# Spectral mixing between two image passes: repacked first-layer weights, second layer by pairs of frequencies

**Trace summary.** How to read it: one execution, slowest core, us unless ns; L and a number is a source line. 1 busy time by engine, 2 the same in 40 slices (tenths; PEclk the granted TensorE clock), 3 DMA queues, 4 the chain that set the end, 5 groups by cost and what they waited for, 6 DMA issues and landing times.

```text
span 1195.3 us, 23710 instructions
## 1 busy us (share of the span) xinstructions
PE 997.6 (83%) x9050; PEld 581.2 (49%) x9050; DVE 736.6 (62%) x1289; ACT 294.5 (25%) x592; POOL 9.5 (1%) x6
## 2 busy tenths in 40 slices
PE   5799999999995969998999987788778777887770
PEld 1144444443353959998555544444444444444340
DVE  2988989899893054452777765465555644654460
ACT  1244434344352024442121211112111011111000
POOL 0000000000000010000000000000000000000000
PEclk9999999999996969997898988878879768778875
DMA  9999999999947035550599999999999999999997
GB/s 383 403 383 403 383 376 418 386 396 416 381 205 158 3 104 162 167 163 1 207 401 424 423 427 427 426 427 424 423 418 377 427 405 399 427 409 403 424 411 320
DMA packets 89669, 410.07 MB, mean 343 GB/s; under 512 B 7200, under 2 KB 42144, under 8 KB 42400
## 3 DMA queue, kind: packets, MB, share of 16 engines
q1 hardware_dynamic: 89632, 409.54, 85.6%
HBM read 275.29 MB, written 134.22 MB: 343 GB/s over the span
## 4 chain that ended last, share of the span: by engine, by line
DMA 52%; PE 24%; DVE 14%; SPq 5%; issue 2%; ACT 0%; DVEq 0%
DMA out<-ring 34%; DMA ring<-in_x 16%; DVE arena L808 11%; PE banks L539 6%; PE banks L598 4%; SPq L295 3%; PE banks L522 3%; PE banks L493 3%; PE banks L584 2%; PE banks L370 2%; DMA arena<-in_L_conv_w_imag 2%; SPq L337 2%; DVE ring L994 1%; PE banks L386 1%; PE banks L528 1%
## 5 line engine op out<-in xcount | busy, mean ns | idle before, releaser
L994 DVE TENSOR_TENSOR ring<-ring,banks 128x512 f32<-128x512 f32 x512 | 321.6, 683 | 261.3 <-DMA ring<-in_x 147.0
L598 PE MATMUL banks<-z,back 64*128 64x512 f32 x1024 | 354.7, 750 | 104.4 <-DVE ring L994 93.3
L808 DVE BATCH_NORM_STATS2 arena<-ring 128x6 f32<-128x512 f32 x512 | 305.3, 679 | 45.5 <-DMA ring<-in_x 45.5
L370 PE MATMUL banks<-ring,early 128*34 128x512 f32 x1024 | 243.6, 603 | 28.5 <-DMA ring<-in_x 28.4
L598 PEld LDWEIGHTS banks<-z,back 64*128 64x128 f32 x1024 | 139.9, 220 | 185.7 <-DVE ring L994 135.6
L584 PEld LDWEIGHTS banks<-back,qs 64*34 64x34 f32 x4096 | 133.2, 118 | 109.1 <-issue 108.2
L766 ACT COPY z<-banks 128x512 f32<-128x512 f32 x128 | 75.0, 586 | 435.6 <-PE banks L584 435.6
L584 PE MATMUL banks<-back,qs 64*34 64x64 f32 x4096 | 153.3, 231 | 0.6 <-ACT qs L758 0.6
L370 PEld LDWEIGHTS banks<-ring,early 128*34 128x34 f32 x1024 | 64.7, 112 | 152.4 <-issue 106.3
L641 ACT COPY arena<-banks 98x512 f32<-98x512 f32 x128 | 73.7, 589 | 149.6 <-PE banks L370 149.6
L539 PE MATMUL banks<-arena 128*64 128x64 f32 (+3 forms) x1088 | 70.1, 223 | 0.0
(11 more groups left out here) (92 smaller groups left out, 369.2 us busy)
## 6 DMA issues: line engine op xcount, KB each, us to landing
ring<-in_x SPq DMA_DIRECT2D x240, 1024.0 KB, 15.3
out<-ring SPq DMA_DIRECT2D x128, 1024.0 KB, 20.6
arena<-in_L_conv_kernel_re SPq DMA_DIRECT2D x34, 256.0 KB, 2.9
arena<-in_L_conv_kernel_im SPq DMA_DIRECT2D x34, 256.0 KB, 3.2
arena<-in_L_conv_w_real SPq DMA_DIRECT2D x1, 2304.0 KB, 15.5
arena<-in_L_conv_w_imag SPq DMA_DIRECT2D x1, 2304.0 KB, 25.9
early<-in_early_c SPq DMA_DIRECT2D x1, 710.0 KB, 11.8
back<-in_back_c SPq DMA_DIRECT2D x1, 256.0 KB, 24.5
```

The lines of the kernel that those rows point to most:

```text
L370: last = nc.tensor.matmul(banks[half * HALF:half * HALF + HB, t % 4], row_basis[:, ht], xs[:, t // 2, ht, half, (t % 2) * WT:(t % 2 + 1) * ...
L598: nc.tensor.matmul(banks[:, 4 + t % 4, :], inverse_basis("rows", half, ht * P, P), zv[half * HALF:half * HALF + KROWS, j % 2, w_at:w_at + ...
L808: last = nc.vector.bn_stats(bnv[:, hf, g, :], xpos[:, hf, g])
L994: v.tensor_tensor(dst, dst, banks[:, 4 + t % 4, :].rearrange("p (w c) -> p w c", c=C), ALU.add).then_inc(added, 1)
```

**Timings so far.**

| what | value |
|---|---|
| median of 3 runs | 1190.96 us (1188.41 to 1195.2) |
| profiled execution, its own time | 1197.16 us |
| its span | 1195.3 us |
| busy share | PE 83%, PEld 49%, DVE 62%, ACT 25%, POOL 1% |
| mean granted TensorE clock | 0.881 of full |
| HBM over the span | 275.29 MB read, 134.22 MB written, 343 GB/s |

**Task.**

```python
    def _L0_conv_ref(x, w_real, w_imag):
        MODES = 12
        x_ft = jnp.fft.fft2(xc, axes=(-2, -1))
        x_ft = x_ft[:, :, :MODES, :MODES]
        w = w_real + 1j * w_imag
        out_ft = jnp.einsum('bcmn,comn->bomn', x_ft, w)
        ...
        return jnp.transpose(jnp.real(out), (0, 2, 3, 1))
    def _L1_conv_ref(X, kernel_re, kernel_im):
        M0F, M0B, M1 = (16, 16, 17)
        kernel = kernel_re + 1j * kernel_im
        Xf = jnp.fft.rfftn(X, axes=(-3, -2), norm='forward')
        Yf = Yf.at[:, :M0F, :M1].set(jnp.einsum('xyij,bxyj->bxyi', kernel[:M0F, :M1], Xf[:, :M0F, :M1]))
        Yf = Yf.at[:, -M0B:, :M1].set(jnp.einsum('xyij,bxyj->bxyi', kernel[-M0B:, :M1], Xf[:, -M0B:, :M1]))
        return jnp.fft.irfftn(Yf, axes=(-3, -2), s=(s1, s2), norm='forward')
    x = x + _L0_conv_ref(_gn(x), L0_conv_w_real, L0_conv_w_imag)
    x = x + _L1_conv_ref(_gn(x), L1_conv_kernel_re, L1_conv_kernel_im)
```

**Change tried.** The first layer's matrices arrive in four pieces, which GpSimd and VectorE repack so that a matrix lies contiguous. The first layer's mixing runs in six chunks of 24 frequencies, each followed by its own placing, statistics and staging. The second layer takes 16 chunks of a pair of rows of frequencies (34 matrices): 17 turns each, with the modes as the weights of TensorE and the matrices as the moving operand, two modes at a time (half of each product is not used). GpSimd builds the modes in four variants; their other half comes by transfers between partitions (`swap`). The products of one row of frequencies go to `q_scratch` in memory in rows of 256 bytes, and each image reads its part back (`load_q`) in the place of `bases` and its turns. `q_buffer` and `frequencies` number the buffers and the pair of rows; the constants and the tile views change with this.

```diff
-CHUNK = 16
-CHUNKS = MODES // CHUNK
...
+CHUNKS = MR - 1
...
+Q_DMAS = 5
...
+        q0 = sb("q0", C * HB, at=xm_at + C * HB * 4)
...
+        q_scratch = nc.dram_tensor("q_scratch", (VAR, B, NR, MR, C), F32).ap()
...
-            sp.wait_ge(turned, B * GROUPS)
-            for rows, w in ((slice(0, C), w_re), (slice(C, P), w_im)):
-                sp.dma_start(w0v[rows], w.rearrange("c o m n -> c o (m n)")).then_inc(w0_loaded, 16)
-
-            def load_k(k, i):
+            for i in range(W0_PIECES):
+                if i == 0:
+                    sp.wait_ge(turned, B * GROUPS)
+                    sp.wait_ge(cols_done, B * COLUMN_PIECES)
+                elif i >= 2:
+                    sp.wait_ge(packed_pool, 2 * (i - 1))
+                for rows, w in ((slice(0, C), w_dram[0]), (slice(C, P), w_dram[1])):
+                    sp.dma_start(w0_rawv[rows, i % 2], w[i]).then_inc(w0_loaded[i], 16)
+
+            def load_k(c):
+                a, e = frequencies(c)
                 for ri in range(2):
-                    src = k_dram[ri][k] if isinstance(k, int) else \
-                        k_dram[ri][bass.ds(k, 1)].rearrange("k p g ej -> p (k g) ej")
-                    sp.dma_start(rawv[:, i, :, ri].rearrange("p g e j -> p g (e j)"), src).then_inc(k_loaded[i], 16)
-
-
-            sp.wait_ge(y0_done, 5)
-            load_k(0, 0)
-            load_k(1, 1)
-            with sp.Fori(1, CHUNKS // 2) as kk:
-                for i in range(2):
-                    sp.wait_ge(regrouped_act, (kk - 1) * 2 + i + 1)
-                    sp.wait_ge(regrouped_dve, (kk - 1) * 2 + i + 1)
-                    load_k(2 * kk + i, i)
+                    src = k_dram[ri][a:e + 1:e - a]
+                    sp.dma_start(rawv[:, c % 2, ri].rearrange("p t j -> p (t j)"), src).then_inc(k_loaded[c % 2], 16)
...
+            def write_q(c):
+                sp.wait_ge(q_out, c + 1)
+                for m, k, tile in (((0, 0, 0), (MR - 1, 1, 1)) if c == 0 else ((c, q_buffer(c)[0], q_buffer(c)[0]),)):
+                    for i in range(4):
+                        src = qov[k][32 * i:32 * i + 32, 0:KK * 2 * C].rearrange("p (kk n o) -> p kk n o", kk=KK, n=2)
+                        dst = q_write[:, i:NR - 1:4, m]
+                        sp.dma_start(dst, src[:, :, i % 2]
+                                     ).then_inc(q_written[k], 16)
+                    sp.dma_start(q_write[:, NR - 1, m], qov[k][tile * HALF:tile * HALF + VAR * B, KK * 2 * C:]
+                                 ).then_inc(q_written[k], 16)
+
+            def load_q(b):
+                for q in range(2):
+                    for r in range(2):
+                        sp.dma_start(q0[q * NR:(q + 1) * NR, r * MR * C:(r + 1) * MR * C],
+                                     q_read[2 * q + r, bass.ds(b, 1)].rearrange("b n mo -> (b n) mo")).then_inc(q_loaded, 16)
+
+            sp.wait_ge(y0_done, 2)
+            load_k(0)
+            sp.wait_ge(y0_done, 3)
+            load_k(1)
+            sp.wait_ge(dve_mix, AFTER["dc1"])
...
+            for c in range(CHUNKS):
+                if c + 2 < CHUNKS:
+                    if c < 2:
+                        sp.wait_ge(regrouped_pool, c + 1)
+                    else:
+                        sp.wait_ge(regrouped_act, c - 1)
+                        sp.wait_ge(regrouped_dve, c - 1)
+                    load_k(c + 2)
+                if c % 2 and c + 3 < CHUNKS:
+                    sp.wait_ge(s_built, c + 1)
+                    swap((c + 3) // 2)
+                if c:
+                    write_q(c - 1)
+            write_q(CHUNKS - 1)
+            sp.wait_ge(pads_cleared, 1)
+            for k, uses in ((0, 1 + CHUNKS // 2), (1, CHUNKS // 2)):
+                sp.wait_ge(q_written[k], uses * Q_DMAS * 16)
+            load_q(B - 1)
...
             def image(k, b, again):
+                if again:
+                    if isinstance(k, int) and k == 0:
+                        sp.wait_ge(first_q_stored, QGROUPS // 2)
+                    sp.wait_ge(q_stored, k * QGROUPS + QGROUPS // 2)
...
+            def y0_chunk(t):
+                pe.wait_ge(x0_stored, (YC * (t + 1) - 1) // 48 + 1)
+                if t >= 2:
+                    pe.wait_ge(y0_stored, t - 1)
+                for f in reversed(range(YC)):
+                    a = max(0, f - WIDE + 1)
+                    last = nc.tensor.matmul(banks[0:C, 4 + t % 2, a * 2 * B:(f + 1) * 2 * B], w0v[:, t * YC + f],
+                                            xs0f[:, t * YC + a:t * YC + f + 1], start=True, stop=True)
                 last.then_inc(y0_done, 1)
...
+            def turn_kernels(c):
+                if c < 2:
+                    pe.wait_ge(regrouped_pool, c + 1)
+                else:
+                    pe.wait_ge(regrouped_act, c - 1)
+                    pe.wait_ge(regrouped_dve, c - 1)
+                for g, ts in enumerate(TGROUPS):
...
+                    for i, t in enumerate(ts):
+                        last = nc.tensor.transpose(banks[:, bank, i * P:(i + 1) * P], raw2v[:, t].rearrange("p ri j -> p (ri j)"),
                                                    const("ident"))
                     last.then_inc(kt_done, 1)
...
+            def mix(c):
+                pe.wait_ge(kt_act, (c + 1) * len(ACT_GROUPS))
+                pe.wait_ge(kt_dve, (c + 1) * len(DVE_GROUPS))
+                pe.wait_ge(s_built, c + 1)
+                if c:
+                    pe.wait_ge(q_out, max(1, c - 1))
+
+                def product(x, tile, n, modes, bank, at, start, stop):
+                    return nc.tensor.matmul(banks[tile * HALF:tile * HALF + modes * VAR * B, bank, at:at + modes * C],
+                                            sscol[:, c % 2, x, n * VAR * B:(n + modes) * VAR * B],
+                                            ktv[c % 2][:, x, n * C:(n + modes) * C], start=start, stop=stop)
+
+                k = q_buffer(c)[0]
+                for kk in range(KK):
+                    for x in range(2):
+                        for tile in range(2):
+                            product(x, tile, 4 * kk + 2 * tile, 2, 4 + (k if c else x), kk * 2 * C,
+                                    x == 0 or c == 0, x == 1 or c == 0)
+                for x in range(2):
+                    last = product(x, k if c else x, NR - 1, 1, 6, 0, x == 0 or c == 0, x == 1 or c == 0)
                 last.then_inc(mixed, 1)
 
-            prepare(0, 0, False)
-            prepare(1, 1, False)
-            mix(0, 0, False)
...
+            place(YCHUNKS - 1)
+            turn_kernels(0)
...
+            turn_kernels(1)
+            for c in range(CHUNKS):
+                mix(c)
+                if c + 2 < CHUNKS:
+                    turn_kernels(c + 2)
...
+            def store_kernels(c):
+                for g in ACT_GROUPS:
+                    ts = TGROUPS[g]
+                    act.wait_ge(kt_done, c * len(TGROUPS) + g + 1)
+                    if c >= 2:
+                        act.wait_ge(mixed, c - 1)
+                    nc.scalar.copy(ktt[c % 2][:, :, :, ts[0]:ts[-1] + 1],
+                                   banks[:, (TBANKS_FIRST if c == 0 else TBANKS)[g], 0:len(ts) * P
+                                         ].rearrange("p (t x q) -> p x q t", x=2, q=HALF)).then_inc(kt_act, 1)
+
+            def regroup(c):
+                act.wait_ge(k_loaded[c % 2], (c // 2 + 1) * 32)
+                act.wait_ge(kt_done, c * len(TGROUPS))
+                nc.scalar.copy(raw2v[:, :, 0], rawv[:, c % 2, 0]).then_inc(regrouped_act, 1)
+
...
+            def store_q(k, j):
+
+                if j == 0:
+                    act.wait_ge(q_loaded, k * 64 + 64)
+                nc.scalar.copy(qsv[0:2 * NR, j * QG:(j + 1) * QG, :],
+                               q0v[0:2 * NR, :, j * QG:(j + 1) * QG].rearrange("nb k o -> nb o k")).then_inc(q_stored, 1)
...
+            def pack_w0(i, f0, f1):
+                pool.wait_ge(w0_loaded[i], 32)
+                o = C // W0_PIECES
+                nc.gpsimd.tensor_copy(w0v[:, f0:f1, i * o:(i + 1) * o],
+                                      w0_rawv[:, i % 2, :, f0:f1].rearrange("p o f -> p f o")).then_inc(packed_pool, 1)
...
+            def regroup(c):
+                pool.wait_ge(k_loaded[c], 32)
+                if c == 0:
+                    pool.wait_ge(y0_done, YCHUNKS - 1)
+                else:
+                    pool.wait_ge(kt_done, len(TGROUPS))
+                nc.gpsimd.tensor_copy(raw2v.rearrange("p t ri j -> p ri t j"), rawv[:, c]).then_inc(regrouped_pool, 1)
...
+            for c in range(CHUNKS):
+                j, first, second = c // 2, *swapped_at(c)[1:]
+                pool.wait_ge(swapped[j % 2], (j // 2 + 1) * 64)
+                if c >= 2:
+                    pool.wait_ge(mixed, c - 1)
+                for x, at in enumerate((first, second)):
+                    turned_x = xswv[:, j % 2, x, at:at + NR * B].rearrange("p (n v b) -> p n v b", v=1, b=B)
```

(249 more changed lines are left out.)

342 lines of the change are left out of this document (137 added, 205 removed).

**Outcome.** The edit cost 24.7% of the run time.

The changed kernel takes 1484.09 us (median of 4 runs, 1481.7 to 1493.2) where the kernel before takes 1191.69 us: a ratio of 1.2467, 95% interval 1.2403 to 1.2532. It is slower by 292 us, outside the predicted range and on the other side. The profiled span is 1479.5 us.

What follows compares the result with a forecast made beforehand. The prediction took TensorE to bound the middle and full DMA engines the stages around it. Gains of 6 us (first layer) and 27 (second), less 3 for read-back, took 30 us off 1191: 1161 us, between 1140 and 1186.

Steps and rivals of the forecast that it cites:

- the prediction's sum: Whole kernel: 6 us from the first layer plus 27 from the second, less 3 for read-back: 30 us off 1191.
- 83 us were forecast: Second-layer loop: 16 chunks at 5.2 us each, from turns, passes and ScalarE's regrouping nearly hidden behind products; 27 us less.
- 2 to 4 us for the whole back stage: Back stage: reading the products back adds 2 to 4 us to DMA engines that are already full.
- about 432 us: End of first layer: second layer's first mix starts about 432 us, where turns began at 438.0; gain 6 us or slightly more.
- 18 us of mixing: First layer: mixing over contiguous weights runs at 62 ns a pass, some 18 us in all, where it took 32.1 us.
- 6 us of waiting for repacked pieces: First layer: repacking the loaded matrices holds the last pieces back by some 6 us.
- The tail through memory: After the second-layer loop: about 9 us through memory, equal to the fold and turns it replaces.
- The strongest way to the other side: Second-layer loop: TensorE waits on regroup, small writes or GpSimd, clock falls; 9 us a chunk, near 1220 us; slower given 0.11.

**Why the prediction was wrong.**

- **The main cause, and the step that failed: the loads of the second layer's matrices had no term in the prediction's sum, and they run on two DMA engines only.** The prediction costed the new loop by its work on TensorE and ScalarE and so took the loads as hidden, as they had been. But each load now picks a pair of rows of frequencies, so its source has an outer dimension of 2. A chunk's 256 packets of 4352 bytes, 168 ns each, go two at a time: 128 x 168 ns is 21.5 us, and a chunk took 22.2 us, 356 us for all 16 where 83 us were forecast. With the same bytes loaded as two transfers of 64 partitions the kernel took 1257.6 us in place of 1484.1. In the old kernel, a source with an outer dimension of 2 for the same bytes raised the time from 1191.5 to 1422.9 us, at a DMA share of 0.13, two engines of 16. The Trainium skill, "DMA: Bandwidth & Descriptors", in the section on why a DMA increments its semaphore by 16, says that a transfer runs on the largest number of engines, up to 16, that divides the slowest dimension of both its sides; for 2 rows on 128 partitions that is 2. The trace agrees, with that share of 0.13 and the packets two at a time.
- **The second cause, the same step for the read-back.** Each image reads its part of the products back from memory, and the prediction put this at 2 to 4 us for the whole back stage, without a working. (The bytes alone, seven reads of 289 KB at the 412 GB/s of the back stage before, come to 5.0 us.) Each read has 17 rows in each of four transfers. The first took 12.4 us from its last issue, which is its 68 packets one after another at 170 ns (11.6 us): one engine carries it all, at a DMA share of 0.06. The same section of the Trainium skill, "DMA: Bandwidth & Descriptors", gives one engine too, since 17 has no divisor up to 16 but 1. In the back stage such reads made TensorE wait 120.9 us in six images, and the stage took 62 us more than before. With 16 rows and one row in two transfers the first read took 1.7 us, the back stage 647 us in place of 700, and the kernel 1422.6 us. Issuing the reads of 17 rows earlier instead gave 1498.9 us: the place alone brings nothing back.
- **The two together are the whole loss.** With both transfers reshaped, matrices by 64 partitions and reads as 16 rows and one, the kernel took 1192.7 us, ratio to before 0.9994 (0.9975 to 1.0014).
- **Right, in part by luck: the first layer.** The second layer's first products were forecast at about 432 us; with both transfers reshaped they began at 431.2. Repacking held the first layer's first products back to 387.9 us (384.8 before), and 48 passes over contiguous weights took 2.90 us, 60 ns a pass, as forecast from the second layer's 62. But the forecast's own terms, 18 us of mixing and 6 us of waiting for repacked pieces, end at about 409 us; the mixing ended at 413.1, and 18 us more went to the last placing, GpSimd's regrouping and the turns of two chunks, for which it gave no sum.
- **Mis-sized: the rest of the sum, of which 30 us were to be gained.** With both transfers reshaped a chunk took 6.1 us and not 5.2 (14 us for 16), as TensorE still waited for the regrouping copy and that for the loads; in three chunks its turns also took 3.86 us, at a granted clock of 0.50. The tail through memory took 13.1 us and not 9 (528.6 to 541.75 us), and the back stage 648.6 us against 638.5, 10 us more and not 2 to 4: a read there still took 12 us to land, and TensorE waited 68.6 us for reads. Together that is some 25 us of the 30 forecast. The profiled span was 5 us shorter (1190.3 against 1195.3), and the timed runs do not differ by more than their noise. So the forecast gain does not stand even without the two shapes, though this run issues twice as many matrix loads and reads as the change does. One product in the prediction is off by a little: 36 passes at 60 to 100 ns are 2.2 to 3.6 us and not 2.1 to 3.4; they took 2.25 us at a granted clock of 1.00.
- **The strongest way to the other side named the symptom, not the cause.** The prediction's rival had TensorE waiting on regroup, small writes or GpSimd at a low clock, 9 us a chunk, 1220 us. TensorE did wait on the regrouping copy, and the granted clock was low (0.66 in the loop; 17 turns took 3.86 us at 0.51 against 2.05 us at 1.00), but the copy waited 241.6 us for the loads. The low clock came with the idle time and set nothing: TensorE's 6.1 us of work lay inside 22.2 us.

**What to carry to other kernels.**

Before costing a transfer by its bytes, read the outermost dimension of both sides in the code: 2 rows gave 52 GB/s at a DMA share of 0.13 and 17 rows a share of 0.06, where loads by 64 partitions brought the loop's share to 0.89. A DMA share that stands at a small fixed fraction (0.13 is two engines of 16) while no compute engine is busy throughout is the sign of it on the page. In the back stage, whose DMA engines were 0.99 busy before, a read of 17 rows cost far more than its bytes (5.0 us for all seven): 54 us of the stage went with that shape. Moving it ahead handed its delay to what was queued behind.

**What was unexpected.**

- From its last issue, a read of 289 KB took 12.4 us alone and 23.6 us in the back stage when it had 17 rows, and 1.7 and 11.9 us with 16 rows and one.
- With both transfers reshaped SyncE needed some 0.4 to 0.6 us for each issue in the loop, so the 22 issues of two chunks took 12.8 us, about the 12.2 us of the chunks themselves.
